# A hybrid layer on one core: where the next batch's LayerNorm and its query and key projections stand in the softmax attention

## The chip, the cores and the metric

The kernel runs on one core of a Trainium2 chip (trn2). Its time is the device time of one execution in microseconds; the median of three runs is 869.23 us (867.27 to 873.85). The engines are called TensorE (PE in the rows, PEld its weight loads), VectorE (DVE), ScalarE (ACT), GpSimd (POOL) and SyncE (SP, which issues copies). Each runs its own instruction list in order; semaphores are the only ties between them.

## The reference, cut to what matters

Four batches of 512 tokens with 256 features in fp32. Four sublayers follow one another, each with a LayerNorm ahead and a residual add behind: a chunked linear attention, a mixture of experts (one shared expert and 8 routed, top 2), a causal softmax attention, and the same mixture of experts again. The change is in the third and the shared expert behind it:

```python
def attn_b(x, qkv_w, qkv_b, out_w, out_b):      # x: (4, 512, 256), H = 16, D = 16
    qkv = (x @ qkv_w.T + qkv_b).reshape(b, t, 3, H, D)
    q, k, v = ...                               # (b, H, t, D)
    q, k = q * emb, k * emb                     # emb: sin and cos of the position
    scores = where(causal, q @ k.T / sqrt(D), -inf)
    return (softmax(scores) @ v).reshape(b, t, c) @ out_w.T + out_b

x = x + attn_b(layernorm(x))
x = x + ffn(layernorm(x))                       # shared expert + top 2 of 8 experts
```

## The kernel before, in words

Every matrix product runs as three passes over fp32 operands split into a high and a low part (`PASSES`); a projection of one half of the features of all 512 tokens (`by_feature`, line 1581) is 6 matmuls of 512 columns, one of 128 tokens (`by_token`, line 1587) 6 of 256. In the second half of the kernel a loop `for b in range(B): attention_b(b); shared(B + b)` runs over the batches on every engine. The routed experts come behind the loop. The order of the work is written out by hand, engine by engine; no scheduler reorders it.

*Start of a batch* (`attention_b`). TensorE projects keys and queries, half 0 then half 1 (`qk_projected`), with value projections between (`v_projected`). VectorE adds the bias and multiplies by `emb` (line 1424), ScalarE makes the high part of half 0 in tile `ks` (946), VectorE the low part (1416). Then copies spread the rows of two heads over the partitions of one slot of `stack` (`rows_pair`): per pair one copy of a constant edge and five of rows, all counted on the semaphore of the slot, `l_st`. Four slots hold pairs tau, tau + 4. SyncE issues most of them (537, 553, 547), ScalarE two of the first pair (989, 991). Slots 0 to 2 lie on the bytes of `hs`, the hidden values of the shared expert, so no copy into them may start before the last down projection (`s_dn`).

*The eight pairs.* For each pair TensorE computes scores by query for the row maxima (1928, with mask matmuls, 1888), VectorE reduces them (1437 to 1442), the shifts are turned and added into the stack (1429), TensorE computes scores by key (1983), ScalarE exponentiates them (964), GpSimd masks the diagonal blocks (736), TensorE multiplies with the values (`products_b`, 2003). Of each pair of the first batches GpSimd also adds a piece of the next batch's expert outputs to its `x` (`combined`, 707), the last at pair 6; ScalarE weighs these (972). Results pass from TensorE to VectorE through a ring of four PSUM banks in the order of a table (`ORDER`).

*End of a batch.* Outputs are divided by the sums (1461, 1466), turned (1940, 1950), split (985, 1475), projected in two halves (`output_projected`, 1961), and added to `x` (`residual`, 1072), with the statistics of the next LayerNorm (1034 to 1039), GpSimd's reciprocal root (649), the normalised rows (1048) and their transposes (1569). TensorE runs matmuls into a bank that nobody reads (`unread`, 1601) where it would wait.

*Shared expert* (`shared`). Three pairs of up projections (1581), routing on VectorE, three down projections (1771) of the hidden values split by ScalarE (884) and VectorE (1336). In it, before the change, the LayerNorm of the next batch's attention is computed (statistics, normalised rows to `xn`, 8 transposes between the first and the second down projection, split into `xt`). GpSimd scatters the rows for the experts at the next batch's start (`rows_out`, 661, eight indirect copies).

## Time and profile before

| | |
|---|---|
| median of three runs | 869.23 us (867.27 to 873.85) |
| the profiled execution | 872.84 us, span 871.1 us |
| TensorE busy | 759.5 us (87%), 5616 matmuls |
| TensorE weight loads | 560.5 us (64%) |
| VectorE busy | 569.5 us (65%) |
| ScalarE busy | 402.0 us (46%) |
| GpSimd busy | 275.6 us (32%) |
| of TensorE: fillers, line 1601 | 79.2 us, 318 matmuls |
| mean granted clock of TensorE | 0.964 |

Busy shares are means over stages with different limits. The granted clock is given as a share of full speed: 1.00 is 2.4 GHz and 0.50 is 1.2 GHz. A row of a timeline gives the start, the time to the end of the last instruction merged into it, and in brackets how long its engine stood idle before it and for whom. Merged matmuls overlap their successors, so the time that a group takes is read from the start of one row to the start of the next.

### The profile page before, as it was taken

The page shows a single profiled execution, that of the slowest core. Times are in us where ns is not written, and L with a number is a line of the kernel's source. Part 1 is how long each engine was busy: PE and PEld are TensorE (multiplying, and loading weights), DVE is VectorE, ACT ScalarE, POOL GpSimd, SP SyncE. Part 2 cuts the span into 40 slices and gives each one's busy share as a digit, 9 for nine tenths or more (in the row PEclk, how much of TensorE's full clock was granted, in tenths as well). Part 3 has the DMA queues.
Part 4 walks back from the last instruction along what each step waited for, and adds up shares of the span by engine and source line. Part 5 has one row for each costly group of instructions (what it writes and reads, how often), then busy time and mean ns, then how long its engine had stood idle before and what let it go on. Part 6 is the DMA issues. An engine that isn't in the chain of part 4 may idle for free.

```text
span 871.1 us, 16815 instructions
## 1 busy us (share of the span) xinstructions
PE 759.5 (87%) x5616; PEld 560.5 (64%) x5616; DVE 569.5 (65%) x1730; ACT 402.0 (46%) x900; POOL 275.6 (32%) x381
## 2 busy tenths in 40 slices
PE   6889699898889999988899988988899989799980
PEld 5768568677667889654457444854475446598970
DVE  5677577677565666468657773877488736655546
ACT  3655446457324555226634462547354542255540
POOL 2110523223332434214513342244225312334430
PEclk9999999999989999989999998999999999999995
DMA  9999503003013333325004510172005200433328
GB/s 288 284 265 261 161 14 98 2 25 122 14 62 93 110 111 111 115 64 180 25 1 125 167 49 1 49 226 68 1 21 151 73 2 7 153 111 117 111 77 292
DMA packets 61451, 91.58 MB, mean 105 GB/s; under 512 B 8120, under 2 KB 46008, under 8 KB 61368
## 3 DMA queue, kind: packets, MB, share of 16 engines
q1 hardware_dynamic: 54168, 71.23, 28.8%
q0 software_dynamic: 6816, 18.75, 6.7%
q8 instruction: 48, 0.79, 0.4%
q10 hardware_dynamic: 384, 0.52, 0.3%
q14 instruction: 35, 0.29, 0.1%
HBM read 36.60 MB, written 41.29 MB: 89 GB/s over the span
## 4 chain that ended last, share of the span: by engine, by line
PE 40%; DVE 11%; issue 9%; POOL 5%; ACT 4%; DMA 3%; SPq 0%; POOLq 0%; DVEq 0%; ACTq 0%
PE bank L1581 7%; PE bank L2003 5%; PE bank L1820 4%; POOL ytd L695 4%; PE bank L1601 4%; PE bank L1840 4%; PE bank L1928 3%; PE bank L1983 2%; PE bank L1771 2%; PE bank L1888 2%; DVE mx L1439 1%; DMA big<-ks 1%; PE bank L1961 1%; DVE xb L1211 1%; PE bank L1830 1%
## 5 line engine op out<-in xcount | busy, mean ns | idle before, releaser
L695 POOL DMA_INDIRECT ytd<-ys,ydest x78 | 74.8, 959 | 132.4 <-ACT ys L921 129.3
L1820 PE MATMUL bank<-w_ex,xT 128*128 x468 | 94.8, 338 | 3.3 <-DVE xT L1374 1.7
L661 POOL DMA_INDIRECT xsd<-xf,sidx x64 | 63.5, 992 | 93.2 <-DVE sidx L1153 72.0
L1820 PEld LDWEIGHTS bank<-w_ex,xT 128*128 128x128 f32 x468 | 73.2, 188 | 9.3 <-issue 8.3
L1601 PE MATMUL bank<-ident 128*128 128x512 bf16 x318 | 79.2, 387 | 0.0
L1840 PE MATMUL bank<-w_ex,hT 88*128 x468 | 76.1, 298 | 2.5 <-ACT hT L914 2.2
L1581 PE MATMUL bank<-xt,w_sg 128*128 128x512 f32 x288 | 74.1, 407 | 4.6 <-ACT xt L780 4.6
L1840 PEld LDWEIGHTS bank<-w_ex,hT 88*128 88x128 f32 x468 | 60.6, 190 | 11.2 <-issue 9.8
L1581 PEld LDWEIGHTS bank<-xt,w_sg 128*128 128x128 f32 x288 | 53.1, 191 | 20.3 <-ACT xt L780 5.6
L649 POOL TENSOR_TENSOR rstd<-vl,cst 128x2 f32<-128x2 f32 x32 | 24.3, 761 | 124.7 <-DVE vl L1039 124.7
L1379 DVE TENSOR_TENSOR hT<-bank,hT 88x256 fp32r<-88x256 f32 x78 | 32.8, 420 | 44.4 <-ACT hT L914 44.4
L964 ACT ACTIVATE work<-bank 128x512 f32<-128x512 f32 (+1 forms) x96 | 45.2, 526 | 26.7 <-PE bank L1983 26.7
L1983 PE MATMUL bank<-big 64*128 64x512 f32 (+3 forms) x256 | 42.3, 368 | 8.7 <-ACT qk L964 5.5
L1771 PE MATMUL bank<-w_sd,big 128*128 128x256 f32 x288 | 42.7, 304 | 8.0 <-DVE big L1336 8.0
L780 ACT CAST xt<-bank 128x512 fp32r<-128x512 f32 x32 | 17.2, 589 | 69.7 <-PE bank L1569 69.0
L670 POOL TENSOR_SCALAR_AFFINE_SELECT work<-work 128x512 f32<-128x512 f32 x32 | 20.1, 636 | 91.2 <-ACT work L851 91.1
L929 ACT ACTIVATE work<-bank 128x176 f32<-128x176 f32 x78 | 24.8, 317 | 51.3 <-PE bank L1820 51.2
L1601 PEld LDWEIGHTS bank<-ident 128*128 128x128 bf16 x318 | 28.5, 99 | 31.0 <-issue 3.0
L1400 DVE TENSOR_TENSOR work<-bank,work 128x176 f32<-128x176 f32 x78 | 26.6, 342 | 33.0 <-ACT work L929 33.0
L921 ACT COPY ys<-bank 128x256 f32<-128x256 f32 x78 | 29.1, 373 | 39.8 <-PE bank L1840 39.8
L1437 DVE TENSOR_REDUCE mx<-bank 128x1 f32<-128x512 f32 x64 | 41.1, 684 | 8.0 <-PE bank L1928 6.5
L1581 PE MATMUL bank<-xt,w_feat 128*128 128x512 f32 x192 | 44.6, 391 | 1.6 <-DVE w_feat L1520 1.6
(232 smaller groups left out, 1815.3 us busy)
## 6 DMA issues: line engine op xcount, KB each, us to landing
xsd<-rowb SPq DMA_DIRECT2D x3, 5590.0 KB, 49.1
xg<-xsd SPq DMA_DIRECT2D x78, 130.0 KB, 2.2
yg<-ytd SPq DMA_DIRECT2D x5, 1024.0 KB, 6.5
big<-edge SPq DMA_DIRECT2D x32, 128.0 KB, 2.8
big<-xt SPq DMA_DIRECT2D x64, 64.0 KB, 2.1
big<-ks SPq DMA_DIRECT2D x56, 64.0 KB, 2.2
xd<-xb SPq DMA_DIRECT2D x6, 512.0 KB, 3.2
ex_raw<-in_gu_t SPq DMA_DIRECT2D x16, 176.0 KB
```

The costliest lines, as they stand in the source:

```text
L661: pool.indirect_dma_start(xsd, bass.IndirectOffsetOnAxis(sidx[:, n % 2, j, t:t + 1], 0), xf[:, t, :], None).then_inc(l_sc, 16)
L695: pool.indirect_dma_start(ytd, bass.IndirectOffsetOnAxis(ydest[:, j:j + 1], 0), ys[:, j % NYS, :], None).then_inc(l_ys[j % NYS], 16)
L964: nc.scalar.activation(probs_at(tau, a)[:, c:c + n], bank[:, NQB + (tau * NJ + y) % NKB, 0:n], ACT.Exp, scale=DK ** -0.5).then_inc(s_e, 1)
L1379: nc.vector.tensor_tensor(hT[0:IH, j % 2, 1], bank[0:IH, 4 + j % 2, 0:2 * P].rearrange("p (i n) -> p i n", i=2), hT[0:IH, j % 2, 0].bitcas ...
L1437: nc.vector.tensor_reduce(mx[:, n, 3:4], src, AX_X, ALU.max).then_inc(s_xf, 1)
L1581: ins = nc.tensor.matmul(dst, weight(a, k), xt[:, c, k, :], start=(n == 0), stop=(n == 3 * KD - 1))
L1601: nc.tensor.matmul(bank[:, o, :], ident16[:, :], ident16[:, None, :].broadcast_to([P, 4, P]), start=True, stop=True, skip_group_check=True)
L1771: ins = nc.tensor.matmul(bank[:, t // 2, (t % 2) * D:(t % 2 + 1) * D], hs[:, 2 * i + a, t * P:(t + 1) * P], w_sd[:, c, i, :], start=(i == ...
L1820: ins = nc.tensor.matmul(bank[:, 2 + j % 2, 0:2 * I], xT[:, j % 2, a, k, :], w_ex[:, bass.ds(w + (c * KD + k) * 2 * I, 2 * I)], start=(n = ...
L1840: ins = nc.tensor.matmul(bank[:, 6 + j % 2, 0:D], hT[0:IH, j % 2, a, i, :], w_ex[0:IH, bass.ds(w + GU_W + (c * 2 + i) * D, D)], start=(n = ...
L1983: ins = nc.tensor.matmul(bank[:, o[a], c:c + L - kb * P], stack[part, tau % NSL, 0, kb * P:(kb + 1) * P], stack[part, tau % NSL, 1, kb * P ...
L2003: ins = nc.tensor.matmul(bank[row:row + 32, 7, kb * P:L], vp[:, kb, 2 * u + odd, 2 * a:2 * a + 2, :], probs_at(odd, place)[:, c0 + c:c0 + ...
```

## The change

Batch 0 keeps its order on TensorE. For batches 1 to 3, LayerNorm, transposes, query and key projections of batch b + 1 move into `attention_b(b)`, behind its last pair; half 0's high part (ScalarE) follows there and its low part (VectorE) in the shared expert. The value projection of batch b + 1 follows the first scores of that batch. New tiles hold what lives longer: `xt2` (the normalised, turned input, on the bytes of a load that is read before) and `xnext` (on those of `ks`); the router's logits move from `qk` to `work`. The ring of banks is turned by two and the slots of `stack` by one, so that pair 0 takes the slot outside `hs` and its rows are copied during the shared expert. Of the copies of pair 1, SyncE issues the edge and three of rows, ScalarE two of rows.

```diff
+QK_BANKS = ((2, 3, 4, 5), (4, 0, 1, 4))
+def ring_bank(k):
+    return (k + 2) % NQB
+def at_slot(tau):
+    return (tau + NSL - 1) % NSL
+        xt2 = at("xt2", [P, 2, KD, L], F32R, W + 16384)
+        xnext = at("xnext", [P, T, D], F32, at_byte["ks"])
...
@@ SyncE, for b in range(B) @@
+                if b:
+                    sp.wait_ge(s_k, b * (NT * NJ))
+                else:
+                    sp.wait_ge(s_dn, ST * B)
+                edges_stacked(at_slot(0))
+                first_stacked(b)
                 sp.wait_ge(s_dn, ST * (B + b))
-                for i in range(NSL):
-                    edges_stacked(i)
-                first_stacked(b)
-                for tau in range(1, 4):
+                edges_stacked(at_slot(1))
+                for i in (0, 1, 4):
+                    sp.dma_start(*rows_pair(1, *(HIGH_ROWS + LOW_ROWS)[i])).then_inc(l_st[at_slot(1)], 16)
+                for tau in range(2, 4):
+                    edges_stacked(at_slot(tau))
                     rows_stacked(b, tau)
...
                 if b + 1 < B:
+                    if b:
+                        sp.wait_ge(s_vpb, 2 * b + 2)
                     sp.wait_ge(s_cb, 8 * (b + 1))
...
@@ GpSimd, masks of the pairs @@
                     for y in range(0, NJ, 2):
+                        if b + 1 < B and (tau, y) == (NT - 1, 2):
+                            rsqrt_ln(ln_b(b + 1))
...
@@ ScalarE, attention_b @@
+                if b == 0:
+                    half_high(0, 0)
+                    act.wait_ge(s_bl, 1)
+                    nc.scalar.dma_start(*rows_pair(0, *LOW_ROWS[0])).then_inc(l_st[at_slot(0)], 16)
+                v_out(b, 0)
+                nc.scalar.activation(spare[:, :], cst[:, C_ONE:C_ONE + 1], ACT.Exp)
+                act.wait_ge(s_dn, ST * (B + b))
                 act.wait_ge(s_bh, 4 * b + 2)
-                nc.scalar.dma_start(*rows_pair(0, *HIGH_ROWS[2])).then_inc(l_st[0], 16)
                 act.wait_ge(s_bl, 2 * b + 1)
-                nc.scalar.dma_start(*rows_pair(0, *LOW_ROWS[0])).then_inc(l_st[0], 16)
-                v_out(0)
-                nc.scalar.activation(spare[:, :], cst[:, C_ONE:C_ONE + 1], ACT.Exp)
-                v_out(1)
-                half_high(1)
+                for group in (HIGH_ROWS[2], LOW_ROWS[0]):
+                    nc.scalar.dma_start(*rows_pair(1, *group)).then_inc(l_st[at_slot(1)], 16)
+                v_out(b, 1)
+                half_high(b, 1)
...
+                if b + 1 < B:
+                    split_hi(ln_b(b + 1))
                 raw_out(NQ - 1)
                 turned_high(1)
+                if b + 1 < B:
+                    half_high(b + 1, 0)
...
@@ VectorE, residual @@
+                behind()
                 if q is not None:
                     normalized(q, x)
...
@@ VectorE, shared @@
+                elif not last:
+                    half_low(b + 1)
+                    logits_read(n)
...
@@ VectorE, attention_b @@
                 for job in ORDER:
+                    if more and job == ("outputs", NQ - 1):
+                        dve.wait_ge(s_cb, 8 * (b + 2))
+                        for h in range(2):
+                            statistics(ln_b(b + 1), h, x_of(b + 1))
+                        normalized(ln_b(b + 1), x_of(b + 1))
+                        split_lo(ln_b(b + 1))
...
+                    if more and job == ("outputs", NQ - 1):
+                        qk_out(b + 1, 0, 0)
+                if more:
+                    qk_out(b + 1, 0, 1)
                 dve.wait_ge(s_xb, b + 1)
-                residual((s_rb, 2 * b), 5, x_of(b), ln_s(B + b), [(s_opb, 2 * b + 1), (s_opb, 2 * b + 2)])
+                residual((s_rb, 2 * b), 5, x_of(b), ln_s(B + b), [(s_opb, 2 * b + 1), (s_opb, 2 * b + 2)],
+                         (lambda: qk_out(b + 1, 1, 0)) if more else (lambda: None),
+                         (lambda: qk_out(b + 1, 1, 1)) if more else (lambda: None))
...
@@ TensorE, scores_by_query @@
                     if tau == n == 0:
+                        pe.wait_ge(s_rko, B + b)
+                        pe.wait_ge(s_lr, B + b)
+                        pe.wait_ge(s_qb, 4 * b + 2)
+                    if tau == 0 and n == 2:
                         pe.wait_ge(s_rx, 2 * (B + b))
-                        pe.wait_ge(s_qb, 4 * b + 2)
...
```

TensorE at the end of batch 0, from the last pair's products to the transposes ahead of the shared expert. `w_out` rows are the output projection, `cst,qk` and `cst,xn` the turned outputs, `ident` rows of 512 the fillers. Before:

```order
L1601 MATMUL bank<-ident 128x512 x4
...
L2003 MATMUL bank<-qk,vp 32x512 x2
...
L2003 MATMUL bank<-xf,vp 32x256 x2
L1961 MATMUL bank<-w_out,xt 128x256 [waits s_xf,s_tl,s_th]
L1961 MATMUL bank<-w_out,xt 128x256 x11
...
L1940 MATMUL bank<-cst,qk 128x128 x3
L1601 MATMUL bank<-ident 128x512 x5
...
L1950 MATMUL bank<-cst,xn 128x128 x3
L1601 MATMUL bank<-ident 128x512 x6
...
L1961 MATMUL bank<-w_out,xt 128x256 x11
L1601 MATMUL bank<-ident 128x512 x16
L1569 MATMUL bank<-cst,xf 128x128 [waits s_tok]
```

And now (`xt_66` is `xt2`):

```order
L2074 MATMUL bank<-qk,vp 32x512 x2
L1635 MATMUL bank<-cst,xnext 128x128 [waits s_tok]
...
L1635 MATMUL bank<-cst,xnext 128x128
...
L2074 MATMUL bank<-xf,vp 32x256 x2
...
L2032 MATMUL bank<-w_out,xt 128x256 x11
...
L2011 MATMUL bank<-cst,qk 128x128 x3
...
L1648 MATMUL bank<-xt_66,w_qkv 128x512 [waits s_lo]
...
L2021 MATMUL bank<-cst,xn 128x128 x3
L1648 MATMUL bank<-xt_66,w_qkv 128x512 x6
...
L2032 MATMUL bank<-w_out,xt 128x256 x11
L1648 MATMUL bank<-xt_66,w_qkv 128x512 x6
...
L1668 MATMUL bank<-ident 128x512 x5
```

The 8 transposes of `xnext` stand between the first and the second group of products, a projection of 6 matmuls stands behind the turned outputs, one before and two behind the second half of the output projection; of 31 fillers in this stretch 6 are left.

VectorE in the same stretch, from the last pair's shift (L1429, now L1481) to the statistics and the normalised rows ahead of the shared expert. Before:

```order
L1429 TENSOR_TENSOR big<-big,bank 128x512 [waits s_x]
...
L1475 TENSOR_TENSOR xt<-bank,xt 128x256
L1072 TENSOR_TENSOR xb<-xb,bank 128x512 [waits s_opb,s_xb]
L1034 BN_STATS st<-xb 128x6 [waits s_rb]
...
L1039 TENSOR_SCALAR vl<-mv 128x2 [waits s_ag]
L1072 TENSOR_TENSOR xb<-xb,bank 128x512 [waits s_opb]
...
L1037 BN_AGGR mv<-st 128x2
L1039 TENSOR_SCALAR vl<-mv 128x2 [waits s_ag]
```

And now, as far as the first statistics behind the residual add (L1122); L1476 is the reading of a projection:

```order
L1481 TENSOR_TENSOR big<-big,bank 128x512 [waits s_x]
L1083 BN_STATS st<-xb 128x6 [waits s_cb]
...
L1088 TENSOR_SCALAR vl<-mv 128x2 [waits s_ag]
...
L1097 TENSOR_SCALAR xnext<-xb,mv,rstd 128x256
L1105 TENSOR_TENSOR xt_66<-bank,xt_66 128x512 [waits s_hi] x2
...
L1518 TENSOR_TENSOR xn<-bank,ve 128x4x2x16
L1476 SCALAR_TENSOR_TENSOR qk<-bank,vec,cst 128x512 [waits s_bp]
...
L1527 TENSOR_TENSOR xt<-bank,xt 128x256
L1476 SCALAR_TENSOR_TENSOR qk<-bank,vec,cst 128x512 [waits s_bp]
L1122 TENSOR_TENSOR xb<-xb,bank 128x512 [waits s_opb,s_xb]
L1476 SCALAR_TENSOR_TENSOR qk<-bank,vec,cst 128x512 [waits s_bp]
L1083 BN_STATS st<-xb 128x6 [waits s_rb]
```

The statistics, `xnext`, `xt_66` and L1476 rows are new here; a third L1476 stands between the add and its statistics, and a fourth follows the second statistics.

ScalarE at the start of batch 1. Before:

```order
L946 CAST ks<-qk 128x512 [waits s_qb] x2
L989 DMA big<-ks 32x512 [waits s_bh]
L991 DMA big<-ks 32x512 [waits s_bl]
L952 COPY vp<-bank 128x8x2x16 [waits s_vpb]
L952 COPY vp<-bank 128x8x2x16
L993 ACT_TABLE_LOAD
...
L952 COPY vp<-bank 128x8x2x16 [waits s_vpb]
```

And now:

```order
L993 COPY vp<-bank 128x8x2x16 [waits s_vpb]
L993 COPY vp<-bank 128x8x2x16
L1033 ACT_TABLE_LOAD
L1033 ACTIVATE spare<-cst 128x1
L1038 DMA big<-ks 32x512 [waits s_bl,s_bh,s_dn]
L1038 DMA big<-ks 32x512
L993 COPY vp<-bank 128x8x2x16 [waits s_vpb]
...
L986 CAST xt<-qk 128x512 [waits s_qb] x2
```

The two copies into `big` stand behind the value copies (`vp`), the table load and a wait for the last down projection, and serve pair 1 instead of pair 0.

## Rows read from the trace of the kernel before

**Rows 1.** Timeline of PE, end of batch 0 (start us, us, what, idle before).

```profile
435.30 1.04 PE L1601 MATMUL bank<-ident 128*128 128x512 bf16 x4
...
438.56 1.70 PE L1961 MATMUL bank<-w_out,xt 128*128 128x256 f32 x12
...
443.94 1.67 PE L1961 MATMUL bank<-w_out,xt 128*128 128x256 f32 x12 [0.33 <-DVE xt L1475]
...
450.20 0.76 PE L1569 MATMUL bank<-cst,xf 128*128 128x128 f32 x4 [0.24 <-DVE xf L1048]
```

**Rows 2.** The same view of POOL, end of batch 0.

```profile
433.24 1.41 POOL L707 TENSOR_TENSOR xb<-xb,yg 128x256 f32<-128x256 f32 x2
...
435.85 0.77 POOL L736 TENSOR_SCALAR_AFFINE_SELECT xf<-xf 128x256 f32<-128x256 f32 x2
...
448.90 0.80 POOL L649 TENSOR_TENSOR rstd<-vl,cst 128x2 f32<-128x2 f32 x1 [1.16 <-DVE vl L1039]
```

**Rows 3.** The same view of DVE, end of batch 0.

```profile
440.73 0.28 DVE L1461 RECIPROCAL ve<-bank 128x8 f32<-128x8 f32 x2 [8.38 <-PE bank L1940]
...
444.99 0.69 DVE L1072 TENSOR_TENSOR xb<-xb,bank 128x512 f32<-128x512 f32 x1 [1.20 <-PE bank L1961]
...
447.58 0.75 DVE L1034 BATCH_NORM_STATS2 st<-xb 128x6 f32<-128x256 f32 x2
...
449.73 0.74 DVE L1048 TENSOR_SCALAR xf<-xb,mv,rstd 128x256 f32<-128x256 f32 x2 [0.26 <-POOL rstd L649]
```

**Rows 4.** The same view of PE, starts of batches 1, 2 and 3.

```profile
466.12 2.91 PE L1581 MATMUL bank<-xt,w_qkv 128*128 128x512 f32 x12
...
481.05 0.27 PE L1888 MATMUL bank<-ident,neg 128*128 128x128 bf16 x2
...
560.49 2.91 PE L1581 MATMUL bank<-xt,w_qkv 128*128 128x512 f32 x12
563.24 1.60 PE L1587 MATMUL bank<-w_qkv,xt 128*128 128x256 f32 x12
564.67 2.91 PE L1581 MATMUL bank<-xt,w_qkv 128*128 128x512 f32 x12
...
569.41 0.28 PE L1888 MATMUL bank<-ident,neg 128*128 128x128 bf16 x2 [1.12 <-DMA big<-ks]
...
573.47 0.28 PE L1888 MATMUL bank<-ident,neg 128*128 128x128 bf16 x2
...
650.15 2.91 PE L1581 MATMUL bank<-xt,w_qkv 128*128 128x512 f32 x12
...
662.65 0.28 PE L1888 MATMUL bank<-ident,neg 128*128 128x128 bf16 x2
```

**Rows 5.** The same view of DVE and PE in the first batch's shared expert.

```profile
462.21 0.68 DVE L1336 TENSOR_TENSOR big<-work,big 128x512 fp32r<-128x512 f32 x1
...
462.95 1.69 PE L1771 MATMUL bank<-w_sd,big 128*128 128x256 f32 x12
```

**Rows 6.** Timeline of ACT and SP, batch 2's start; last row: page, DMA issues.

```profile
564.87 0.51 ACTq L989 DMA_DIRECT2D big<-ks  x1
...
566.42 0.65 ACT L952 COPY vp<-bank 128x256 f32<-128x256 f32 x2 [1.58 <-DVE ks L1416]
567.09 1.28 ACT L993 ACT_TABLE_LOAD   x1
...
566.11 10.88 SPq L547 DMA_DIRECT2D big<-ks  x15
...
big<-ks SPq DMA_DIRECT2D x56, 64.0 KB, 2.2
```

**Rows 7.** One stretch (busy by engine, PEclk, DMA); PE timeline, batch 1 end.

```profile
478.00:480.00 2.00, 2.00 (x9) 0.76 (x7) 0.78 (x3) 1.68 (x4) 0.00 (x0) 0.50 0.55 161
...
527.47 1.89 PE L1601 MATMUL bank<-ident 128*128 128x512 bf16 x4
...
532.91 1.70 PE L1961 MATMUL bank<-w_out,xt 128*128 128x256 f32 x12
```

More of the change, by code:

```diff
@@ L283, in build, with logits_of, turned_to, normal_to @@
         edge = nc.dram_tensor("edge", (2, DK, 2, L), F32, kind="Internal").ap()
+        def logits_of(n):
+            return work[0:32, 4, :] if B <= n < 2 * B - 1 else logits1
+        def turned_to(q):
+            return xt2 if q in LATER_B else xt
+        def normal_to(q, t):
+            return xf[:, t, 0:D] if q in SHARED_LN else xnext[:, t, :] if q in LATER_B else xn[:, t, :]
         def probs_at(tau, place):
@@ L901, in shared @@
                 high(ST - 1)
-                if not last:
+                if not last and n < B:
                     split_hi(ln_s(n) + 1)
@@ L1065, in low_part, with residual @@
                                                    ALU.mult, ALU.subtract).then_inc(w_lo, 1)
-            def residual(done, first, x, q, before, between=lambda: None):
+            def residual(done, first, x, q, before, between=lambda: None, behind=lambda: None):
                 semaphore, count = done
@@ L1323, in shared @@
                 split_lo(ln_s(n))
-                if not last:
-                    if n < B:
-                        dve.wait_ge(l_x[(b + 1) % 2], 16 * ((b + 1) // 2 + 1))
-                    else:
-                        dve.wait_ge(s_cb, 8 * (b + 2))
+                if not last and n < B:
+                    dve.wait_ge(l_x[(b + 1) % 2], 16 * ((b + 1) // 2 + 1))
                     for h in range(2):
@@ L1795, in shared @@
                 down(0)
-                if not last:
+                if not last and n < B:
                     pe.wait_ge(s_h, ST * n + 2)
@@ L2006, in products_b @@
                     ins.then_inc(s_pvb, 1)
[L2008 to L2013 removed]
+                more = b + 1 < B
+                if b == 0:
+                    for op in range(2):
+                        qk_projected(0, 0, op)
+                    v_projected(0, 0)
+                    for op in range(2):
+                        qk_projected(0, 1, op)
+                    v_projected(0, 2)
                 scores_by_query(0, 0)
+                if b:
+                    v_projected(b, 0)
                 for t in range(NT + 3):
@@ L2033, in attention_b @@
                         turned_outputs(r)
+                    if t == NT + 1 and more:
+                        qk_projected(b + 1, 0, 0)
                     if t in HALF_DONE:
@@ L2045, in attention_b @@
                         scores_by_key(t - 1, 4)
-                    if t == NT:
-                        unread(3, 4)
+                    if t == NT and not more:
+                        unread(1, 4)
                     if t + 1 in OUTPUTS_AT:
                         products_b(r + 1 if odd else (t - 2) // 2, 0)
-                    if t == NT + 1:
-                        unread(3, 5)
-                unread(3, 6)
-                output_projected(1)
-                unread(3, 16)
+                    if t == NT and more:
+                        turned_in(ln_b(b + 1))
+                    if t == NT + 1 and not more:
+                        unread(1, 5)
+                if more:
+                    qk_projected(b + 1, 0, 1)
+                    output_projected(1)
+                    qk_projected(b + 1, 1, 0)
+                    qk_projected(b + 1, 1, 1)
+                    wait_read(("outputs", NQ - 1))
+                    unread(3, 6)
+                else:
+                    unread(1, 6)
+                    output_projected(1)
+                    unread(1, 16)
             pe.wait_ge(l_cst, 16)
```

143 lines of the change are left out of this document (73 added, 70 removed).

## The prediction, made before the change was run

> **What bounds the kernel now.** I read the page's totals first: TensorE is busy 87% of the span and no other engine over 65%, but busy TensorE here includes filler matmuls (line 1601), so the share alone decides nothing. So I took the timeline of each engine around the first of the three places where one batch of the softmax attention hands over to the next (430 to 482 us), then the same events at the other two.
>
> At a batch's end the work is one chain over all engines. TensorE issues 4 fillers at 435.30, value products up to 438.56, two half output projections (438.56, 443.94), and its transposes for the shared expert end at 450.96 [rows 1]. Between the second half projection and that end the chain is VectorE's: residual, statistics, normalising [rows 3]. VectorE was idle for 8.38 us before 440.73, and GpSimd has little to do [rows 2, 3]: that idle time is the room into which the change puts its LayerNorm.
>
> At a batch's start TensorE is the chain until the scores. I call X the moment when the shared expert's last down projection ends and, before, the first projection starts: 466.12, 560.49 and 650.15. The scores of head pair 1 (second pair) start at 481.05, 573.47 and 662.65 [rows 4]. So X to pair 1 takes 14.93, 12.98 and 12.50 us. These stretches are what the change can shorten.
>
> **What leaves a batch's start.** Four projections of 6 matmuls each: two take 563.24 - 560.49 = 2.75 us, so 1.37 each and 0.229 a matmul [rows 4]. The value projection stays but moves behind the first scores: 12 matmuls in 564.67 - 563.24 = 1.43, the next 6 in 0.72. Also gone is the wait for pair 0's rows, since these are now copied during the shared expert. The 8 transposes of the next batch in the shared expert leave too. I give them nothing: VectorE finishes the operand of the next down projection at 462.21 + 0.68 = 462.89 and that projection starts at 462.95, so they filled a wait [rows 5]. Were that wrong, they would bring at most 3 x 0.8 = 2.4 us.
>
> **What then limits pair 1.** From pair 0's first scores to pair 1's takes 573.47 - 569.41 = 4.06 us with 6 value matmuls inside [rows 4]. Adding 12 + 6 value matmuls (2.15) would put pair 1 at X + 6.2. But pair 1's rows go to a slot that the shared expert's hidden values hold until X, so none can be copied earlier. Four of six copies are SyncE's: at 10.88 / 15 = 0.73 us an issue they are out by X + 2.9 [rows 6]. The other two are ScalarE's, and in its order they stand behind the value copies and the Exp table. ScalarE's steps: first scores and 12 value matmuls end at X + 0.6 + 1.4 (the 0.6 is a third of 4.06 less 0.72 of value matmuls and 6 fillers of 0.24 from rows 1); two value copies 567.09 - 566.42 = 0.67; table load 1.28 and the tiny Exp after it, 1.5 together; two issues of 0.51. That is X + 5.2. The landing: at the second handover the last ScalarE issue ended by 566.42 and TensorE went on at 569.41, 2.99 us [rows 6, 4]. The page's median landing of such copies is 2.2. I take 3.0, since GpSimd's eight scatters and SyncE's rows still run there as now, so the rows are complete at X + 8.2. Three fillers (0.72) stand behind that wait, so pair 1's scores start at X + 9.0 instead of X + 6.2. The start then gains 5.9 + 4.0 + 3.5 = **13.4 us** over three handovers. Bounds: 21.8 if the rows are never late, 10 if landing takes a microsecond more.
>
> In the Trainium skill, "DMA: Bandwidth & Descriptors", section on the anatomy of one DMA, a transfer costs about 2.0 us fixed plus its bytes at 436 GB/s, so 2.15 us for 64 KB; by that estimate the rows are complete 0.85 us earlier per handover and my total would be 2.6 us lower. The 2.99 us of the trace is higher, and the sum goes by the trace.
>
> Pair 2 and pair 3 have slack: SyncE needs 6 issues each, X + 7.3 and X + 11.7, plus 3 for landing, against first use at about X + 13.5 and X + 18. GpSimd's scatters cover the same stretch as before. The first batch keeps its order on TensorE; its pair-1 copies by ScalarE follow a 1.5 us table load and land without scatters beside them, about a microsecond before use: zero.
>
> **What a batch's end pays.** (a) LayerNorm of the next batch. It needs the last sum of the expert outputs, which GpSimd ends at 433.24 + 1.41 = 434.65 [rows 2]. Two sets of statistics follow: one takes 1.15 up to its successor (447.58 to 448.73, which is 449.73 less 0.74 and the 0.26 wait), with its last operation 1.24, so 2.4: 437.05. GpSimd's reciprocal root 0.80: 437.9. The second pair of tiles and its transposes took 450.96 - 449.73 = 1.23 [rows 1, 3]: 439.1. In TensorE's order these transposes stand ahead of the second and third groups of products, about two thirds of 438.56 - 435.30 - 0.97 = 2.29, so 1.5: 440.6 where the output projection used to start at 438.56. The root also stands ahead of GpSimd's last three masks (0.41 and 0.77) [rows 2], done at 439.1, so they are not later than the transposes. **+2.0.** (b) The first projection (1.37) stands where 5 fillers (1.2) stood: **+0.2**. The second fits where VectorE and ScalarE are splitting the turned outputs and 6 fillers stood: 0. (c) VectorE reads the third projection between the first residual add and its statistics. That projection is issued after the output projection: second half 0.70, projection 1.37, minus the add that runs meanwhile (0.69), plus the reading itself (0.70, same size as the add) [rows 3]: **+2.1**. (d) The fourth projection is read between statistics and normalising: 0.70, less the 0.26 wait for GpSimd that it covers: **+0.44**. Together 4.75 per handover, **14.2 us** for three. ScalarE's added copies fall in its idle time. If (a) were wholly hidden this would be 8.2.
>
> Without the clock the sum is 14.2 - 13.4 = +0.8 us.
>
> **The clock.** After the first handover's wait the granted clock stood at 0.50 (1.2 GHz) in 478 to 480 [rows 7], and that handover took 1.95 us more to pair 1 than the second, which waited less. The changed order has a wait of about 2.8 us before pair 1 at every handover, and about 2.4 us of idle before the shared expert's transposes, since 16 fillers became 6. The first price is 2.0 for each of the two handovers that escaped it: 4.0. For the second I add 1.5 in all, one fall out of three. Zero and 14 are the ends. Total: **+6.3 us** against the profiled execution (872.84, span 871.1). That execution is 3.6 above the median 869.23; I carry the difference over to the median: 875.
>
> **The rivals.**
> 1. *The trade as summed*, 875; chance 0.43, spread 870 to 880.
> 2. *TensorE's clock falls at the batch's end too* (slower). Place: between the last key scores and the output projection, where fillers go and about 3 us of waiting comes. The second batch shows it now: from fillers to output projection 532.91 - 527.47 = 5.44 against 3.26 in the first [rows 7, 1], 2.2 us more. Two more batches: 4.4. The idle before the shared expert at 2.0 each in all three: 6.0. With the 4.0: 0.8 + 14.4 = +15.2, 884. It decides if the granted clock is near 0.5 in either stretch. For: the gaps there already bring it once in three. Against: the first and third batches kept 1.00. Chance 0.25. The Trainium skill's "TensorE: Matmul & The Clock Gate", Part 1, says that the gate sets the clock by how busy the engine has recently been, which speaks for this rival and against the removal of fillers.
> 3. *Pair 1's rows are in time* (landing near 2.2, or TensorE later than I think): 21.8 - 14.2 = -7.6, 862. Against: the copies sit behind the table load by program order. Chance 0.17.
> 4. *The LayerNorm hides in VectorE's 8.38 us*: (a) is zero, then +6.3 - 6.0 = +0.3, 870. For: the room is there; against: the sum it needs comes 3.4 us after that idle time begins. Chance 0.15.
>
> **Numbers.** Predicted 875. Range 862 to 885: the ends are rivals 3 and 2. About 1% (8.7 us) can be told from no change here; the three runs shown differ by 6.6. Slower by more: rival 2 and a part of rival 1, 0.32. Faster by more: a part of rival 3 and a little of 4 combined with it, 0.17. Within: 0.51.
>
> **What would show it.** Timeline of TensorE at the three handovers: first scores right at X; a wait for the row copies before pair 1, near 2.8 us; X to pair 1 near 9.0. At the end: transposes from xnext ending about 4.5 us after GpSimd's last sum; output projection 2 us later; the statistics of the residual starting about 2 us after the add. If X to pair 1 is 6.2, rival 3 holds; if the output projection is not later, rival 4. The whole fails if the last batch or the first attention changes, which I hold equal.

## The result and the profile after

The changed kernel takes 877.21 us (median of 7 runs, 873.64 to 880.98) where the kernel before takes 871.72 on the same chip (7 runs, 867.27 to 877.19): a ratio of 1.0077 with a 95% interval of 1.0043 to 1.0112, so 6.7 us slower by the ratio (the two medians are 5.5 apart). Its profiled execution took 875.68 us, span 873.7 (before: 872.84 and 871.1).

The two profiled executions have to be lined up before they are compared. The last sum of expert outputs ahead of the first handover ended at 434.65 in the execution before [rows 2] and at 431.96 in this one: up to there TensorE's order is the same, and over the executions of all kernels below that moment lies between 431.4 and 442.9 us. From it to the end of the span the kernel before takes 436.5 us and the changed one 441.7, 5.3 more. Only what lies behind that moment is compared here. One difference ahead of it is left out by this: in the first batch, whose copies stand in another place now, TensorE waits 0.58 us for pair 0's rows, and before it did not.

The page's first part and the row of granted clocks, changed kernel:

```profile
PE 753.1 (86%) x5541; PEld 558.1 (64%) x5541; DVE 569.2 (65%) x1730; ACT 401.8 (46%) x900; POOL 275.9 (32%) x381
...
PEclk9999999999989999999989999999889999899995
```

The busy shares are those of before within a point. So the timelines of the three handovers decide. Times below are sums over all three of them, read from the starts of the same events in each trace; "filled" is the last pair of experiments, treated further down.

| stretch, sum over three handovers, us | before | after | before, filled | after, filled |
|---|---|---|---|---|
| GpSimd's last sum to first output projection | 14.5 | 20.7 | 12.9 | 18.2 |
| first to second output projection | 16.1 | 18.0 | 16.1 | 16.7 |
| residual add to end of shared expert's transposes | 17.9 | 25.2 | 17.9 | 24.7 |
| first 12 up projections | 9.7 | 15.2 | 9.7 | 9.7 |
| shared expert's end (X) to pair 1 | 40.4 | 22.9 | 38.4 | 24.0 |
| together | 98.6 | 102.0 | 95.0 | 93.2 |

**The start of a batch.** TensorE after X = 472.03 (start, time, what, idle before it in brackets), where [rows 4] have 14.93 us to pair 1:

```profile
472.03 0.28 PE L1956 MATMUL bank<-ident,neg 128*128 128x128 bf16 x2
...
474.97 1.70 PE L1654 MATMUL bank<-w_qkv,xt 128*128 128x256 f32 x12
476.51 0.82 PE L1668 MATMUL bank<-ident 128*128 128x512 bf16 x3
...
478.87 0.82 PE L1668 MATMUL bank<-ident 128*128 128x512 bf16 x3 [1.11 <-DMA big<-ks]
479.53 0.28 PE L1956 MATMUL bank<-ident,neg 128*128 128x128 bf16 x2
```

and ScalarE in the same place:

```profile
474.41 0.37 ACT L993 COPY vp<-bank 128x256 f32<-128x256 f32 x1 [5.54 <-PE bank L1654]
474.50 0.48 ACTq L1038 DMA_DIRECT2D big<-ks  x1
...
475.00 0.62 ACTq L1038 DMA_DIRECT2D big<-ks  x1
475.07 1.28 ACT L1033 ACT_TABLE_LOAD   x1
```

The first scores stand right at X and pair 1 comes at X + 7.50 (7.63 and 7.80 at the other two). The wait for pair 1's rows is there, but it is 1.11 us. The second block shows why: ScalarE's two issues (L1038, on the row named ACTq) stand behind the table load (L1033) in the program, and yet they started at 474.50 and 475.00, beside the value copies and ahead of the load's start at 475.07.

**The end of a batch.** TensorE, first handover; the fences of [rows 1] and [rows 3] are the same places before:

```profile
434.75 0.76 PE L1635 MATMUL bank<-cst,xnext 128*128 128x128 f32 x4 [1.07 <-DVE xnext L1097]
435.81 0.85 PE L1635 MATMUL bank<-cst,xnext 128*128 128x128 f32 x4 [0.30 <-DVE xnext L1097]
...
439.02 2.28 PE L2032 MATMUL bank<-w_out,xt 128*128 128x256 f32 x12
...
445.20 1.66 PE L2032 MATMUL bank<-w_out,xt 128*128 128x256 f32 x12 [0.23 <-DVE xt L1527]
446.70 2.91 PE L1648 MATMUL bank<-xt,w_qkv 128*128 128x512 f32 x12
449.45 1.47 PE L1668 MATMUL bank<-ident 128*128 128x512 bf16 x6
453.07 1.66 PE L1635 MATMUL bank<-cst,xf 128*128 128x128 f32 x8 [2.16 <-DVE xf L1097]
455.19 5.49 PE L1648 MATMUL bank<-xt,w_sg 128*128 128x512 f32 x12 [0.46 <-ACT xt L821]
```

VectorE between the residual add and the statistics, where [rows 3] have 447.58 - 444.99 with two statistics in it and nothing else:

```profile
446.25 0.69 DVE L1122 TENSOR_TENSOR xb<-xb,bank 128x512 f32<-128x512 f32 x1 [0.49 <-PE bank L2032]
448.29 0.75 DVE L1476 SCALAR_TENSOR_TENSOR qk<-bank,vec,cst 128x512 f32<-128x512 f32 x1 [1.35 <-PE bank L1648]
448.95 0.74 DVE L1083 BATCH_NORM_STATS2 st<-xb 128x6 f32<-128x256 f32 x2
```

The reader is to see the bracket [1.35 <-PE bank L1648]: VectorE stands behind the third projection, and the statistics start 2.70 us after the add (0.72 before). TensorE in turn idles 2.16 us ahead of 453.07. What followed that idle is in the granted clock (stretch, its length, PE busy, PEclk, DMA):

```profile
450.00:452.00 2.00, 0.92 (x5) 1.00 0.00 0
452.00:454.00 2.00, 0.93 (x6) 1.00 0.00 0
454.00:456.00 2.00, 1.54 (x6) 0.50 0.00 0
456.00:458.00 2.00, 2.00 (x6) 0.50 0.00 0
```

At 0.50 (1.2 GHz) the first 12 up projections took 460.61 - 455.19 = 5.42 us; before, at 1.00, 3.24. It was so at all three handovers (5.42, 4.33, 5.41).

### The profile page after: what moved, and what is told of

Same layout as the page of the kernel before. It is cut to its first block, busy times and chain, and to the rows that moved or that the text cites. A ratio compares the mean times of both kernels' runs of the same rounds, so it can differ in the third digit from the quotient of the medians.

```text
span 873.7 us, 16669 instructions
## 1 busy us (share of the span) xinstructions
PE 753.1 (86%) x5541; PEld 558.1 (64%) x5541; DVE 569.2 (65%) x1730; ACT 401.8 (46%) x900; POOL 275.9 (32%) x381
## 4 chain that ended last, share of the span: by engine, by line
PE 36%; DVE 11%; issue 9%; POOL 5%; DMA 4%; SPq 4%; ACT 4%; POOLq 0%; DVEq 0%; ACTq 0%
PE bank L1648 7%; PE bank L1887 4%; POOL ytd L736 4%; PE bank L2074 4%; PE bank L1907 4%; PE bank L1838 2%; PE bank L1999 2%; PE bank L1668 2%; SPq L577 2%; PE bank L2032 2%; PE bank L2054 2%; PE bank L1956 1%; PE bank L1635 1%; DVE st L1083 1%; DMA big<-xt 1%
## 5 line engine op out<-in xcount | busy, mean ns | idle before, releaser
L1648 PE MATMUL bank<-xt,w_sg 128*128 128x512 f32 x288 | 79.8, 432 | 4.4 <-ACT xt L821 4.4
L1648 PEld LDWEIGHTS bank<-xt,w_sg 128*128 128x128 f32 x288 | 57.5, 207 | 21.0 <-ACT xt L821 5.7
L1668 PE MATMUL bank<-ident 128*128 128x512 bf16 x243 | 60.8, 387 | 3.8 <-DMA big<-ks 3.8
L821 ACT CAST xt<-bank 128x512 fp32r<-128x512 f32 x32 | 17.2, 589 | 79.5 <-PE bank L1635 79.2
L1838 PEld LDWEIGHTS bank<-w_sd,big 128*128 128x128 f32 x288 | 40.7, 213 | 11.5 <-DVE big L1394 11.0
L2074 PE MATMUL bank<-work,vp 128*32 128x512 f32 (+3 forms) x256 | 46.7, 474 | 0.0
```

What stands on the lines that cost most here:

```text
L1648: ins = nc.tensor.matmul(dst, weight(a, k), x[:, c, k, :], start=(n == 0), stop=(n == 3 * KD - 1))
L1668: nc.tensor.matmul(bank[:, o, :], ident16[:, :], ident16[:, None, :].broadcast_to([P, 4, P]), start=True, stop=True, skip_group_check=True)
L1838: ins = nc.tensor.matmul(bank[:, t // 2, (t % 2) * D:(t % 2 + 1) * D], hs[:, 2 * i + a, t * P:(t + 1) * P], w_sd[:, c, i, :], start=(i == ...
L2074: ins = nc.tensor.matmul(bank[row:row + 32, 7, kb * P:L], vp[:, kb, 2 * u + odd, 2 * a:2 * a + 2, :], probs_at(odd, place)[:, c0 + c:c0 + ...
```

## The experiments

All ratios are to the kernel before, timed on the same chip as the kernel in question. The runs of e1, e3, e4 and e5 share one chip, those of e2, e7, e8 and e9 a second, those of e11, e12 and e10 a third. There are 10 to 12 runs of each, and 6 of e10. The intervals are near ±0.004, so what one edit does is read from the local times of a trace first, and from a ratio where it is large enough.

### e1: more fillers ahead of the shared expert

```diff
-                    unread(3, 6)
+                    unread(3, 15)
```

> Changed kernel with 15 instead of 6 fillers ahead of the shared expert's transposes (batches 0 to 2), nothing else. Theory C (clock): the first 12 up projections took 5.42, 4.33 and 5.41 us in the changed kernel and 3.24 before because TensorE stood idle for about 2.2 us ahead of the transposes and then ran at 1.2 GHz. With the gap filled they take 3.24 again, 5.5 us less in all: ratio to the kernel before 1.001 to 1.003. Rival W (waits only): the clock falls anyway, since the waits further up remain; 5.4 us stay and the ratio stays 1.008, or rises if fillers end after the rows are ready.

Measured: 871.33 us, ratio 0.9962 (0.9931 to 0.9994).

```profile
454.70 3.41 PE L1668 MATMUL bank<-ident 128*128 128x512 bf16 x15
458.32 1.41 PE L1635 MATMUL bank<-cst,xf 128*128 128x128 f32 x8 [0.21 <-DVE xf L1097]
460.29 3.30 PE L1648 MATMUL bank<-xt,w_sg 128*128 128x512 f32 x12 [0.56 <-ACT xt L821]
```

Nine matmuls that compute nothing, in time that was idle, give the up projections their 3.24, 3.24 and 3.21 us back, 5.5 in all. The statistics still start 2.70 after the add, so the wait itself is untouched and this is the clock alone. The whole gained twice what I had expected; the two intervals allow 4 to 16 us between e1 and the changed kernel, and the traces vouch for 5.5 of it.

### e3: projections three and four read later

```diff
-                         (lambda: qk_out(b + 1, 1, 0)) if more else (lambda: None),
-                         (lambda: qk_out(b + 1, 1, 1)) if more else (lambda: None))
+                         )
+                if more:
+                    qk_out(b + 1, 1, 0)
...
                     half_low(b + 1)
+                    qk_out(b + 1, 1, 1)
                     logits_read(n)
```

with PSUM banks 2 and 7 for these two projections, so that nothing else needs the banks so long.

> Changed kernel with the third and fourth projection read by VectorE later: the third behind the normalised rows, the fourth in the shared expert behind the low part of half 0; they go to banks 2 and 7 for that. Nothing left out. Theory: from the residual add to its statistics 2.70 becomes 0.73, from the add to the end of the transposes 8.4 becomes about 6.0, so 7.3 us less for three handovers; idle ahead of the transposes shrinks to about nothing too, and if the clock fell through it, another 5.5 less: ratio 0.994 to 1.000. Rival: the readings come back in the shared expert, where they stand ahead of the router's logits and delay its exponentials by 0.7 us each and the second half of the work; then about 3 us less only, ratio 1.004.

Measured: 866.24 us, ratio 0.9926 (0.9896 to 0.9957), faster than the kernel before. (Its profiled execution was its longest, span 875.2, so only local times are read from it; e8, e9 and e10 repeat the 0.72, the 5.97 and the 3.24.)

```profile
453.32 0.69 DVE L1122 TENSOR_TENSOR xb<-xb,bank 128x512 f32<-128x512 f32 x1 [0.49 <-PE bank L2036]
454.04 0.75 DVE L1083 BATCH_NORM_STATS2 st<-xb 128x6 f32<-128x256 f32 x2
```

Add to statistics is 0.72 again, add to the end of the transposes 5.96, and the up projections take 3.21 to 3.24 with only the 6 fillers: without the wait there is no idle, and without the idle the clock did not fall there. Two instructions' place in VectorE's order so cost 7.3 us of waiting and 5.5 of clock. The ratio agrees: from 1.0077 to 0.9926 is 13.2 us. The rival, a delay inside the shared expert, fell: from the routing to X it is 11.35 to 11.39, before 11.35 to 11.37.

### e4 and e7: the turning behind the last products

e4 moves the 8 transposes of the next batch behind the last pair's products, with GpSimd's root behind the masks and ScalarE's split behind its last copy; e7 adds four fillers ahead of the products, as before the change.

```diff
-                    if t == NT and more:
-                        turned_in(ln_b(b + 1))
...
                     if t == NT + 1:
+                        if more:
+                            turned_in(ln_b(b + 1))
                         output_projected(0)
```

```diff
-                    if t == NT and not more:
+                    if t == NT:
                         unread(1, 4)
```

> Changed kernel with the next batch's LayerNorm no longer ahead of the last pair's products: its 8 transposes stand behind all products, ahead of the first half output projection, GpSimd's root behind its last masks, ScalarE's high part behind the copy of the raw outputs. Theory: from GpSimd's last sum to the output projection 7.06, 6.06 and 7.61 us become 3.9 to 4.7 (0.8 of transposes on top of the 3.9 of the kernel before), and the clock stays at 1.00 there: 7 us less, ratio 0.999 to 1.001. Rival: the wait only moves, since the first projection then waits for the split parts; from output projection to output projection 5.6 becomes 7 and only the clock's share (3 us) comes back, ratio 1.004.

> e4_ln_behind (the turning of the next batch's rows only behind the last pair's products, the root and the split behind them too) with the four fillers that the kernel before had ahead of these products. Theory (in e4 the products ran at half clock because nothing ran ahead of them): the granted clock is near 1.00 there, last sum to output projection 4.0 to 4.7 us at all three handovers (6.62/6.62/5.48 in e4), some 5 us less in all, ratio 0.992. Rival (the products' own wait brings the fall, fillers or not): as e4, ratio 0.998. The reads of projections three and four and the idle ahead of the shared expert stay as in the changed kernel (first up projections 3.2 to 5.4 us).

Measured: e4 872.23 us, ratio 0.9978 (0.9946 to 1.0009); e7 882.28 us, ratio 1.0055 (1.0018 to 1.0092). Last sum to output projection was 6.62, 6.62, 5.48 in e4 and 6.39, 7.61, 4.76 in e7. TensorE never waits for the LayerNorm in either, so the order works; but the fillers did not hold the clock, and my reading of e4 was wrong. e4's stretches show that the clock was going down at 434 already, under the key scores, before the place where the fillers would stand:

```profile
434.00:436.00 2.00, 1.08 (x6) 0.66 0.00 0
436.00:438.00 2.00, 2.00 (x18) 0.50 0.25 66
```

and e7 has both cases, its second and third handover (the four fillers, then the output projection):

```profile
529.58 1.89 PE L1668 MATMUL bank<-ident 128*128 128x512 bf16 x4
...
536.32 1.68 PE L2032 MATMUL bank<-w_out,xt 128*128 128x256 f32 x12
```

```profile
622.20 1.04 PE L1668 MATMUL bank<-ident 128*128 128x512 bf16 x4
...
626.31 1.68 PE L2032 MATMUL bank<-w_out,xt 128*128 128x256 f32 x12
```

The same instructions take 6.74 us with the clock down and 4.11 with it up: 2.6 us is the price of one fall there. Of the 6.7 us by which e7's ratio is over e4's, the traces show only 1.9 (the up projections behind the shared expert's idle, 4.54, 4.64, 4.12 against 4.95, 3.23, 3.22); the rest stays unexplained.

### e5: ScalarE's row copies ahead of its table load

```diff
-                v_out(b, 0)
-                nc.scalar.activation(spare[:, :], cst[:, C_ONE:C_ONE + 1], ACT.Exp)
                 act.wait_ge(s_dn, ST * (B + b))
...
                     nc.scalar.dma_start(*rows_pair(1, *group)).then_inc(l_st[at_slot(1)], 16)
+                v_out(b, 0)
+                nc.scalar.activation(spare[:, :], cst[:, C_ONE:C_ONE + 1], ACT.Exp)
```

> Changed kernel with ScalarE's two copies of pair 1 ahead of the value copies and the Exp table, in all batches. As predicted blind (ScalarE's issues decide the wait ahead of pair 1): 1.1 us of wait per handover goes, X to pair 1 from 7.5 to 6.4, 3.3 us less, ratio 1.004. Rival from the trace of the changed kernel (SyncE's third row copy is issued by 475.23, ScalarE's second by 475.62, so SyncE decides next): X to pair 1 falls by 0.2 to 0.4 only, ratio 1.007.

Measured: 876.1 us, ratio 1.0042 (1.0004 to 1.008). X to pair 1 is 6.62, 6.60 and 7.20 us. ScalarE, SyncE and TensorE (X is 476.92):

```profile
477.12 1.79 ACTq L1036 DMA_DIRECT2D big<-ks  x2
```

```profile
477.61 2.85 SPq L648 DMA_DIRECT2D big<-ks  x3
```

```profile
482.88 0.82 PE L1668 MATMUL bank<-ident 128*128 128x512 bf16 x3 [0.23 <-DMA big<-ks]
```

The issues began 2.3 us earlier (X + 0.2 instead of X + 2.5) and pair 1 came 0.88 earlier at the first handover: then SyncE's three, out at X + 3.5, are the last, and only 0.23 us of wait is left to win (0.22 and 0.84 at the other two). So ScalarE's copies did set the end of the wait, by 0.9 us at the first handover (1.0 and 0.6 at the others). The ratio's interval overlaps that of the changed kernel, so this stands on the local times.

### e2: fillers at both places

e1, and four fillers (`unread(1, 4)`) ahead of the transposes from `xnext`.

> Beside e1_fill_end (15 fillers instead of 6 ahead of the shared expert) four fillers stand again ahead of the transposes of the next batch's rows, where the kernel before had them. Theory (the clock falls there because TensorE idles 1.07 + 0.30 us ahead of these transposes, and the products behind them then run at half speed): the granted clock stays at or near 1.00 in the 6 us behind, last sum to output projection falls from 7.6/7.6/7.1 us in e1 to 5.0 to 5.6, and the ratio from 0.996 to 0.989. Rival A (the LayerNorm chain alone sets the start of the output projection, the clock is a side effect): 7.1 to 7.6 stays, ratio 0.996. Rival B (0.96 us of fillers only delays the transposes): 8 or more, ratio 0.999.

Measured: 877.77 us, ratio 0.9996 (0.9962 to 1.0031), which is not told apart from e1. Last sum to output projection 7.74, 6.56, 6.50. The clock had gone before these fillers too:

```profile
442.00:444.00 2.00, 1.32 (x10) 0.56 0.00 0
444.00:446.00 2.00, 2.00 (x9) 0.50 0.21 66
```

So not the 1.07 + 0.30 us ahead of the transposes brings it down, as I held in this expectation. It stands at 0.56 while TensorE is still in the last pair's key scores, and those have three gaps of their own, which no kernel so far had touched:

```profile
440.82 0.49 PE L2054 MATMUL bank<-big 64*128 64x512 f32 x2 [0.47 <-ACT work L1005]
442.00 0.72 PE L2054 MATMUL bank<-big 64*128 64x128 f32 x4 [0.68 <-ACT qk L1005]
443.39 0.58 PE L2054 MATMUL bank<-big 64*128 64x256 f32 x2 [0.68 <-ACT qk L1005]
```

As the brackets say, TensorE waits each time for ScalarE to have read a bank. The kernel before has the same three, [0.47], [0.68], [0.68]. Over the six us ahead of an output projection the mean granted clock was under 1.00 in 36 of 40 places (10 kernels, four batches each). The count has to be split before it is read. Where TensorE's old order stands (all of the kernel before, and the last batch of the other nine) it is 11 of 13, and the kernel before has both exceptions, its first and third batch; in the changed order it is 25 of 27. Of handovers in the old order there are only three here, one of them with the clock down, so whether the change makes the fall more frequent at a handover stays open.

### e11 and e12: the three gaps filled

8 fillers in these gaps, in the kernel before (e11) and in e2 (e12). The lines are those of e12; e11 writes its fillers to bank 3 instead of 1.

```diff
+                    if tau == NT - 1:
+                        if y == 0:
+                            wait_read(("shift", tau))
+                        unread(1, (2, 3, 3)[y // 2])
                     if g + 1 >= NKB:
```

> The kernel before, with 8 fillers in the three gaps (0.47, 0.68, 0.68 us, TensorE waiting for ScalarE's Exp) of the last pair's key scores, 2, 3 and 3 of them. Theory (these gaps, the same in every kernel here, are what brings the clock down at a batch's end, and whether it falls is chance): last sum to output projection 3.9 to 4.1 us at all three handovers and at the last batch, where the profile of before has 3.91/6.64/3.92; the granted clock 1.00 in the 8 us behind; ratio 0.996 to 0.999. Rival (the clock falls there for another reason, as the vp products' narrow tiles): one or more of the three at 6.6, ratio 1.000 or more.

> e2_fill_both with the same 8 fillers in the gaps of the last pair's key scores: the changed kernel's order with every idle place of a batch's end filled. Theory: no granted clock under 1.00 from the last key scores to the shared expert, last sum to output projection 5.2 to 5.7 at all three (7.74/6.56/6.50 in e2), ratio 0.994 to 0.996 (0.9996 in e2). What is left over the kernel before is then the waits alone, without the clock. Rival (the LayerNorm chain sets it): 6.5 or more, ratio as e2.

Measured: e11 869.46 us, ratio 0.9969 (0.9936 to 1.0002); e12 869.82 us, ratio 0.9974 (0.9936 to 1.0012). The last sum to output projection is 4.28, 4.29, 4.28 in e11 and 6.06, 6.05, 6.06 in e12: no scatter is left, and in all 12 places of e10, e11 and e12 the granted clock is 1.00. Both are longer than I expected (3.9 to 4.1 and 5.2 to 5.7), and e11 is 0.37 over the 3.91 of the kernel before. That the fillers are not free is seen at the first group, which waits for VectorE's read; that this wait makes up the 0.37 is not shown:

```profile
524.38 0.60 PE L1601 MATMUL bank<-ident 128*128 128x512 bf16 x2 [0.30 <-DVE big L1429]
524.91 0.51 PE L1987 MATMUL bank<-big 64*128 64x512 f32 x2
```

e12 against e11 is the change with the clock held at the batch's end, the last two columns of the table: +5.3 for the LayerNorm, +6.8 for the reads, +0.6 for the projections' place, -14.4 at the start, together -1.7 us over the handovers, and the two ratios are equal within 0.001. **With the clock held at the batch's end, no loss of the change is left**, as far as intervals of ±0.003 to ±0.004, near 3 us, can tell. The clock was not held everywhere: it fell behind e12's first pair 1, and in e11 as follows. And e12 has all fillers at once, so that the three gaps alone would do in the changed kernel was not tried; e2 shows only that the new places alone do not.

e11 shows one more thing. Its handovers are 3.7 us shorter than in the kernel before, and its time hardly moved. The clock fell elsewhere: 4 to 8 us after pair 1's scores (478.09) in the second batch, and once in each of the next two batches' pairs, where the profile of before has 1.00 throughout.

```profile
482.00:486.00 4.00, 3.30 (x18) 0.77 0.49 134
486.00:490.00 4.00, 3.98 (x20) 0.50 1.05 375
490.00:494.00 4.00, 4.00 (x18) 0.50 0.52 178
```

The kernel before in the same place (pair 1 at 481.05 [rows 4]), as busy and not slowed:

```profile
485.00:489.00 4.00, 3.26 (x24) 1.00 0.65 204
489.00:493.00 4.00, 3.34 (x27) 1.00 0.90 321
```

This is no proof that holding the clock at one place loses it at the next: e1, e3, e4, e7, e8 and e9, none of which held it at the batch's end, have such falls among the pairs too (e1 from 492, e8 from 499), and e12, which held it, has none there but the one behind its first pair 1. One execution of each cannot part the two.

### e8, e9 and e10: the edits together

e8 is e3 with e7, e9 adds e5, e10 adds the fillers in the three gaps.

> e7_ln_fill and e3_late_read together: the third projection is read behind the residual's statistics and the fourth in the shared expert, and the turning stands behind the products with four fillers ahead of them. If the prices add: residual add to statistics 0.72, first up projections 3.24, last sum to output projection 4.0 to 4.7, shared expert to pair 1 about 7.5: 13 us for the reads and 8 to 10 for the turning less than the changed kernel, ratio 0.981 to 0.984. Rival (they are two names for one wait, GpSimd's or ScalarE's order brings it back elsewhere): not under 0.990.

> e8_late_ln_fill with ScalarE's two row copies issued ahead of its value copies and table load (e5_copies_first). From the traces: 0.87 us less to pair 1 at each handover, 2.6 in all, ratio 0.003 under e8_late_ln_fill. From e5's own time (ratio 1.0042 against 1.0077 of the changed kernel) the same. Rival (what pair 1 gains is given back at the value products, which now wait for their bank): equal to e8 within 0.001.

> e9_all with the same 8 fillers. Theory: last sum to output projection 4.8 us at all three (4.77/6.34/6.39 in e9; 4.8 is its one handover at full clock), 3 us less in all, ratio 0.989 to 0.990 (0.9931 in e9). Rival (fillers bring the clock nothing there): ratio 0.993 or more.

Measured: e8 872.77 us, ratio 0.9935 (0.9903 to 0.9967); e9 871.49, 0.9931 (0.9892 to 0.9969); e10 860.82, 0.9876 (0.9825 to 0.9927). The waits went as expected in e8 (0.72, 5.97, 3.24), but last sum to output projection stayed at 7.59, 7.52, 7.71, the clock being down in all three, and so the sum missed its 0.981 to 0.984 by 0.010. e9 brought pair 1 to 6.63, 6.61 and 6.40, and no more than 0.0004 in the ratio; with intervals of ±0.003 to ±0.004 that does not part the 0.003 I expected from the rival's nothing. e10, with the clock held (5.14 at all three), is faster than both kernels, and by 0.9% than e11, the kernel before with the same fillers (ratios 0.9876 and 0.9969 on one chip, their intervals just apart, and 6 runs of e10 against 12). TensorE in e10, first handover (end, then start; X is 467.32):

```profile
438.75 1.09 PE L1637 MATMUL bank<-cst,xnext 128*128 128x128 f32 x8
439.60 1.68 PE L2036 MATMUL bank<-w_out,xt 128*128 128x256 f32 x12
...
450.74 1.46 PE L1637 MATMUL bank<-cst,xf 128*128 128x128 f32 x8
...
473.25 0.82 PE L1670 MATMUL bank<-ident 128*128 128x512 bf16 x3 [0.20 <-DMA big<-ks]
```

No idle ahead of either group of transposes, and 0.20 ahead of pair 1. The five stretches of the table come to 79.2 us here, 19.5 under the kernel before; from GpSimd's last sum of the first handover to the end it is 423.2 against 436.5, 13.2 less. The 6 us between are given back behind the starts: from pair 1 to GpSimd's next last sum the second and the third batch take 3.6 and 2.2 us more than before, and the clock fell once in each. The first of the two:

```profile
478.00:482.00 4.00, 2.97 (x20) 0.83 0.73 237
482.00:486.00 4.00, 3.98 (x20) 0.50 0.57 188
```

Which of the small waits there would have to be filled was not tried.

## Why the prediction was right and where it was not

The total was near: 6.3 us more forecast, 6.7 measured, 875 against a median of 877.21. That nearness is in part luck, since terms missed in opposite directions: the start gained 8.1 us more than its two terms said (13.4 less 4.0 for the clock, against 17.5), the batch's ends paid more than theirs, by 4.0 for the clock ahead of the shared expert and by 1.5 around the output projections, and 1.9 came outside both.

- **Pair 1's wait (term 13.4, missed).** The start gained 17.5 us. The step that failed is "ScalarE's steps ... X + 5.2": I added the table load and the tiny Exp ahead of the issues because they stand ahead in the program. The trace has the issues over at 475.62, X + 3.6, beside the load. From there to TensorE going on at 478.87 it is 3.25 us, so the 3.0 for the landing, taken from the trace, was nearly the right size. The Trainium skill's "DMA: Bandwidth & Descriptors", section on the anatomy of one DMA, fits its 2.0 us and bytes at 436 GB/s to copies issued by GpSimd, and these are ScalarE's; the prediction's estimate of 2.15 from it is not borne out by this wait, where the trace has 3.25 with other copies beside it (DMA share 0.83 to 0.90 in 476 to 480). SyncE's issues were later than the X + 2.9 of the prediction, at X + 3.2, which did not decide here and did in e5. Rival 3 did not hold either: the rows are late, by 1.1 to 1.4.
- **The clock behind that wait (4.0, missed).** It was not paid: the waits were 1.11, 1.25 and 1.41 us, and the granted clock is 1.00 over the four us around pair 1's start at all three handovers. Longer ones came up by chance in other kernels: 1.72 (e12) and 2.23 (e3) brought the clock down (the six fillers behind them took 2.68 and 2.74 us instead of 1.47), 1.83 (e4) and 2.01 (e12) did not. So the term hung on the 2.8 that the step above had given, and even there it would have been a chance and not a price for each handover.
- **(a) The LayerNorm (2.0 each, right).** 5.3 us over three with the clock held in both kernels, against 6.0. In the profiles of the changed kernel and the one before it is 6.3, with the clock down in three places and in one. Rival 4 fell. Its remedy, the turning behind the products, works in e10: 5.14 there, 6.06 in e12, 4.28 in e11, so about half of the price was the place of the transposes. The other half, 0.9 us, stays with them behind the products.
- **(b) The first projection's place (0.2, right)**: 5.57 against 5.38 from first to second output projection in e12. In the changed kernel two of the three were at 6.2, on a clock not yet back.
- **(c) and (d) The reads (2.5 each, right)**: 7.3 over three against 7.6, and e3 took them away alone.
- **The idle ahead of the shared expert (1.5, mis-sized)**: "one fall out of three" was three out of three, 5.5 us (e1). It is no certainty either: the same idle of 2.15 us was followed by the fall at one handover of three in e4 and at three of three in e5 and in e7, 10 of 12 with the changed kernel's own. That step is where rival 2 was nearer, with its 6.0.
- **Rival 2's other place, between the last key scores and the output projection**, was named rightly but for the wrong reason: I saw the waits that the change adds as what would decide. The clock falls there in nearly every kernel and batch (36 of 40). Three gaps that were always there have a part in it: filling the new ones alone (e2) changed nothing, and with these filled too the clock held. In the profiled execution of before two of three handovers escaped; the last batches, in the same order, fell in all ten kernels, so [rows 7] need not be the exception I took it for, but three handovers do not say how often the kernel before pays there.
- **Removing the transposes from the shared expert (0, right)**: routing to X is 11.36 before and 11.42 after, and the down projection still waits 0.65 for VectorE.

Over the handovers the profiled executions differ by +3.4 us and outside these stretches by 1.9 more, of which 1.0 lies in the last two down projections of the last batch's shared expert, whose work did not change (5.29 us against 4.25, the clock being down longer); this remainder is scatter as far as the traces tell. The Trainium skill's "TensorE: Matmul & The Clock Gate", Part 1, on a second way for the clock to fall, says that TensorE can lose it through frequent short idles between groups of matmuls that cycle through PSUM banks. The three gaps of 0.47 to 0.68 us, each a wait for ScalarE to leave a bank, agree with it, and so does e11, where the clock held once they were filled.

## What to carry to other kernels

Moving work from where it is waited for to where an engine idles has to be priced with the place in each in-order queue: here one read put between an add and its statistics cost 2.0 us of waiting and, with the idle that it made, 1.8 of clock, and the same read behind the normalised rows cost nothing that the traces show. Where a wait opens on TensorE, put matmuls that nobody reads into it, and count every gap around it, not only the new one; a profile in which a stretch kept its clock says little of the next execution. And before an order is called a loss, run it with its waits and its clock apart: moves that lost 0.8% gained 1.2% once both were mended, 0.9% of it over the kernel before with the same fillers.

## What the runs showed of the hardware

- ScalarE's queue issued two DMAs (474.50, 475.00) that stand behind an activation and a table load in its program, before the load started (475.07, 1.28 us).
- The idle of 2.16 us ahead of the shared expert's transposes was followed by 0.50 at all three handovers of the changed kernel, and at 10 of 12 with those of e4, e5 and e7. Ahead of pair 1, waits up to 1.41 us were not followed by it, and of four longer ones (1.72, 1.83, 2.01, 2.23) two were.
- Holding the clock in one place did not keep it in the next: with it at 1.00 at the batch's end (e11) it fell among the pairs, as it did in kernels that had not held it.
- Eight filler matmuls in three gaps of 0.47, 0.68 and 0.68 us went with a granted clock of 1.00 in 12 of 12 places, against 4 of 40 without them.
